# A four-layer transformer kernel: the first attention issues its products of probabilities and values for two chunks of keys at a time

## The chip, the cores and the metric

The kernel runs on one core of a Trainium2 chip. Its time is the time of one execution on the device in microseconds (us). The engines go by the names of the profile: PE is TensorE (matrix products; PEld its weight loads), ACT is ScalarE, DVE is VectorE, POOL is GpSimd, SP is SyncE, which issues most of the transfers.

## The reference

Four sublayers follow each other, each with a residual and a layer norm: softmax attention, a mixture of 64 experts, linear attention, a mixture of 8 experts. The change touches the first one:

```python
# x: 4 x 1024 x 256, 16 heads of 16
scores = jnp.einsum('bhqk,bhsk->bhqs', Q, K) / jnp.sqrt(jnp.asarray(dk, x.dtype))
mask = jnp.tril(jnp.ones((s, s), dtype=bool))
scores = jnp.where(mask, scores, jnp.asarray(-jnp.inf, scores.dtype))
attn = jax.nn.softmax(scores, axis=-1)
out = jnp.einsum('bhqs,bhsk->bhqk', attn, V)
...
x = _layernorm(x + _L0_attn_ref(x, L0_attn_WQ, L0_attn_WK, L0_attn_WV, L0_attn_WO), axis=-1)
x = _layernorm(x + _L0_ffn_ref(x, ...), axis=-1)
```

The experts' choice (the routing) works on the output of the first norm: logits, the best three of 64, a place in each expert's list of slots, and a scatter of the row to that place in memory.

## The kernel before

The attention is worked in 16 **sets**: a set is one sequence of 1024 positions and four heads (sequence `s // 4`, heads `s % 4`). Each set passes twice over its scores.

The *first pass* finds each query's maximum. It is cut into 38 **units** of at most 512 columns (`scores1`, L615, with L618 adding the mask on the diagonal). A unit goes into one of three PSUM banks, `a_aux`, and VectorE takes its maxima (`maxima`, L913) and gives the bank back. The maxima are transposed (`turn_max`, L628), negated and split into two bfloat16 rows (`make_rows`), and a transfer puts these rows behind the queries, so that the second product subtracts them by itself.

The *second pass* works on 12 **chunks** of up to 512 queries by 128 keys: chunks 0 to 3 are the first half of the queries (512, 384, 256 and 128 wide), 4 to 8 are 512 wide, and 9 to 11 have 384, 256 and 128. For each chunk TensorE makes the scores of two heads (`scores2`, L640, `u` = 0) and of the other two (`u` = 1). Each goes into a bank pair of its own, `a_ps`, from which ScalarE writes the exponentials into one of four buffers of `a_prob` (`exponentials`, L777). The next chunk's scores of the same `u` wait until that exponential is done. GpSimd cuts the diagonal chunks (`select`, L843). Then `values` (L654) multiplies the probabilities by the values, the four heads side by side in strips of 32 columns of the array, in float32, and adds up in `a_ps_o`. ScalarE copies the sums (`copy_o`, L784), TensorE transposes them (`turn_heads`, L662) and VectorE divides (`divide`).

The order of all this is one list, `plan`, made ahead of time; each engine goes through it and issues its part, and waits where a semaphore says so. `step_atoms(s)` writes the part of set `s`: the second pass of set `s`, with the first pass of set `s + 1` spread between its pieces by their columns (each piece of `work` carries a cost, and a unit is put in whenever the cost done calls for it). `LAG = 2` says by how many chunks the values stay behind the scores. The side work of a set is in `side_of`: projections of later positions (sets 0, 2, 3, 6, 7), the output projection of the sequence before (`turn_a` L671, `project_out` L680; sets 4, 8, 12 and 15), and the routing (`turn_y` L688, `logits` L698, `positions` L708; sets 5, 6, 9, 10, 13, 14). All of it uses the same three banks in one fixed turn. A projection (L594) has a longer way: ScalarE casts the result (L756), and VectorE takes the rest (`remainder`, L907) and gives the bank back.

The waits that the change bears on are these:

```python
if m:
    pe.wait_ge(exped, 2 * m + u - 1)          # scores2: the exponential that empties this bank
...
pe.wait_ge(exped, 2 * (N2 * s + n) + 2)       # values: both exponentials of the chunk
...
if m >= 4:
    act.wait_ge(used, m - 3)                  # exponentials: the values four chunks ago
```

Of the kernel before, what the change touches and what calls it, by code (L numbers as in the profile page):

```python
# [285 lines left out]
def layer_zero(nc, c, w, ew, ins, dram, tokens, gidx, gate):  # L286
# [6 lines left out]
    QT = CH // P  # L293
    HALVES = S // CH
    LAG = 2
# [14 lines left out]
    for q in range(QT, ST):  # L310
# [4 lines left out]
    pass2 = [(j, k, max(j * CH, k * P), (j + 1) * CH - max(j * CH, k * P))  # L315
             for j in range(HALVES) for k in range(QT * (j + 1))]
# [12 lines left out]
    def side_of(s):  # L329

        side = {n: [] for n in range(N2 + 1)}

        def put(places, atoms):
            for n, atom in zip(places, atoms):
                side[n].append(atom)

        b, g = divmod(s, G)
        for u, at in ((3, 0), (4, 2), (5, 3), (6, 6), (7, 7)):
            if s == at:
                put((2, 3, 4, 5, 6, 8, 9, 10), project_atoms(u))  # L340
        if b and g == 0:
            put((2, 3, 4, 5), out_atoms(2 * b - 2))
            put((7, 8, 9, 10), out_atoms(2 * b - 1))
        if b and g in (1, 2):
            put((2, 2, 3, 4, 8, 10, 12), choose_atoms(2 * b - 3 + g))
        if s == N - 1:
            put((9, 10, 11, 12), out_atoms(UNITS - 2))
        return side

    def step_atoms(s):  # L350

        ahead = s + 1 < N
        side = side_of(s)
        work = []
        for n in range(LAG, N2):
            w_ = pass2[n][3]
            work += [(("s2", s, n, u), 3 * w_) for u in range(2)]
            work += [(atom, 0) for atom in side[n]]
            if n == QT + LAG:
                work.append((("heads", s, 0), 512))  # L360
            work.append((("av", s, n - LAG), 2 * pass2[n - LAG][3]))
        tail = [("av", s, N2 - 2), ("av", s, N2 - 1)]
        if ahead:
            tail = [("s2", s + 1, 0, 0), ("s2", s + 1, 0, 1)] + tail + [("s2", s + 1, 1, 0), ("s2", s + 1, 1, 1)]
        tail.append(("heads", s, 1))
        plan, i, done, first = [], 0, 0, 0
        total, all_first = sum(cost for _, cost in work), sum(w_ + 60 for w_ in width)
        for atom, cost in work:
            plan.append(atom)
            done += cost  # L370
            while ahead and i < N1 and (first + (width[i] + 60) / 2) * total <= done * all_first:
                first += width[i] + 60
                plan.append(("p1", s + 1, i))
                i += 1
                if i == NLOW + 2:
                    plan.append(("max", s + 1, 0))
        if not ahead:
            return plan + tail + side[N2]
        plan += [("p1", s + 1, k) for k in range(i, N1)]
        return plan + tail[:2] + [("max", s + 1, 1)] + tail[2:] + side[N2]  # L380
# [5 lines left out]
    for s in range(N):  # L386
        plan += [("begin", s)] + step_atoms(s)
# [1897 lines left out]
```

## Time and profile before

| | |
|---|---|
| time, median of 3 executions | 2216.17 us (2212.28 to 2220.34) |
| the profiled execution | 2210.07 us, of which 2208.4 are the span of the core |
| TensorE busy | 1786.4 us, 81% of the span |
| VectorE, ScalarE, GpSimd busy | 939.2, 825.4 and 486.6 us |
| attention of the first layer | from about 60 us to 822 us of the span |

A matmul's end in the profile is modelled, and one matmul overlaps the next. So the distance from one start to the next says more than the duration, and an idle time of TensorE that is shown is a little shorter than the true one.

### The profile page before, as it was taken

What the parts mean: (1) busy time and instruction counts of PE and PEld (TensorE: products, weight loads), DVE (VectorE), ACT (ScalarE), POOL (GpSimd) and SP (SyncE); (2) the same over time, 40 slices, a digit from 0 to 9 for tenths busy, and PEclk for the clock granted to TensorE, in tenths of its full rate; (3) what the DMA queues carried; (4) which work ended last, traced back from release to release, by engine and by line L of the source; (5) the groups of instructions that cost most, each with busy time, mean ns of one, the idle gap of its engine ahead of it and who ended that gap; (6) DMA issues with size and microseconds to landing.
All of it is one profiled execution on the core that took longest, in us unless ns stands there. A gap on an engine that the chain in (4) does not pass through costs nothing. (4 is left out here: it accounts for less than half of the span.)

```text
span 2208.4 us, 36743 instructions
## 1 busy us (share of the span) xinstructions
PE 1786.4 (81%) x13152; PEld 1290.4 (58%) x13152; DVE 939.2 (43%) x2673; ACT 825.4 (37%) x1764; POOL 486.6 (22%) x580
## 2 busy tenths in 40 slices
PE   6489898896897882699999997278888865999970
PEld 3144343443433432699999996156666654999970
DVE  1457567755785755001101111357765541111117
ACT  3055446453554551233333332244344321333322
POOL 5021111330241243000000001644563322111110
PEclk9599999998999995899999999699999977999995
DMA  5927555663643320899999996444443205224006
GB/s 177 192 78 139 134 136 111 170 157 88 140 84 61 60 83 32 278 348 346 343 343 344 340 349 205 140 80 87 93 89 61 35 23 178 96 76 138 18 23 218
DMA packets 278475, 336.31 MB, mean 152 GB/s; under 512 B 24004, under 2 KB 242299, under 8 KB 277696
## 3 DMA queue, kind: packets, MB, share of 16 engines
q1 hardware_dynamic: 264128, 308.42, 49.8%
q0 software_dynamic: 14208, 26.06, 4.4%
q8 instruction: 84, 1.38, 0.3%
q14 instruction: 55, 0.45, 0.1%
HBM read 248.16 MB, written 90.60 MB: 153 GB/s over the span
## 5 line engine op out<-in xcount | busy, mean ns | idle before, releaser
L777 ACT ACTIVATE a_prob<-a_ps 128x1024 f32<-128x1024 f32 (+3 forms) x384 | 297.5, 812 | 323.9 <-PE a_ps L640 321.9
L615 PE MATMUL a_aux<-a_kop,a_qop 96*128 96x512 bf16 (+3 forms) x768 | 240.0, 349 | 56.7 <-DVE a_y L944 23.4
L913 DVE TENSOR_REDUCE a_mpart<-a_aux 128x1 f32<-128x512 f32 (+3 forms) x432 | 269.5, 661 | 36.7 <-PE a_aux L618 19.6
L1197 ACT ACTIVATE e_hT<-e_ps_h,ew_b 128x128 f32<-128x128 f32 x512 | 146.0, 368 | 311.6 <-PE e_ps_h L1173 311.5
L615 PEld LDWEIGHTS a_aux<-a_kop,a_qop 96*128 96x128 bf16 x768 | 76.9, 100 | 237.1 <-issue 96.6
L640 PE MATMUL a_ps<-a_qop,a_kop 98*128 98x512 bf16 (+3 forms) x768 | 189.4, 336 | 24.8 <-DMA a_qop<-a_mrow 23.1
L1706 POOL DMA_INDIRECT m_ans<-s_answers,k_gidx x96 | 91.6, 954 | 519.4 <-POOLq L2244 485.6
L843 POOL TENSOR_SCALAR_AFFINE_SELECT a_prob<-a_prob 128x512 f32<-128x512 f32 x128 | 82.0, 641 | 524.9 <-ACT a_prob L777 524.7
L1173 PE MATMUL e_ps_h<-e_xT,e_w 128*128 128x128 f32 x1536 | 179.4, 275 | 0.0
L1173 PEld LDWEIGHTS e_ps_h<-e_xT,e_w 128*128 128x128 f32 x1536 | 175.4, 192 | 0.1
L1149 PE MATMUL e_ps_y<-e_w,e_hT 128*128 128x256 f32 x768 | 173.5, 379 | 0.0
L654 PE MATMUL a_ps_o<-a_prob,a_val 128*32 128x512 f32 (+3 forms) x1536 | 166.1, 513 | 0.0
L2096 ACT ACTIVATE f_hT<-f_ps_h,ew_b 128x128 f32<-128x128 f32 x320 | 91.1, 368 | 189.5 <-PE f_ps_h L2078 189.5
L1149 PEld LDWEIGHTS e_ps_y<-e_w,e_hT 128*128 128x128 f32 x768 | 142.3, 190 | 17.4
L1215 DVE TENSOR_TENSOR e_ys<-e_ps_y,e_b 128x256 f32<-128x256 f32 x48 | 20.4, 425 | 305.1 <-PE e_ps_y L1149 305.1
L913 DVE TENSOR_REDUCE a_mlow<-a_aux 128x1 f32<-128x384 f32 (+3 forms) x176 | 105.2, 637 | 102.2 <-PE a_aux L618 99.4
L640 PEld LDWEIGHTS a_ps<-a_qop,a_kop 98*128 98x128 bf16 x768 | 65.8, 101 | 81.6 <-issue 20.7
L2078 PE MATMUL f_ps_h<-f_xT,f_w 128*128 128x128 f32 x960 | 112.1, 275 | 0.0
L2078 PEld LDWEIGHTS f_ps_h<-f_xT,f_w 128*128 128x128 f32 x960 | 109.6, 192 | 0.1
L2057 PE MATMUL f_ps_y<-f_w,f_hT 128*128 128x256 f32 x480 | 108.4, 379 | 0.0
L858 POOL DMA_INDIRECT s_slots<-a_y,a_sidx x96 | 94.4, 983 | 62.5 <-DVE a_sidx L1005 36.3
L618 PE MATMUL a_aux<-c_future,c_identb 128*128 128x128 bf16 x512 | 106.6, 232 | 0.0
(259 smaller groups left out, 2730.7 us busy)
## 6 DMA issues: line engine op xcount, KB each, us to landing
e_w<-w SPq DMA_DIRECT2D x96, 1024.0 KB, 8.4
ew_w<-w SPq DMA_DIRECT2D x36, 1024.0 KB, 7.9
a_qop<-s_qparts SPq DMA_DIRECT2D x192, 64.0 KB
a_kop<-s_kparts SPq DMA_DIRECT2D x96, 128.0 KB
f_w<-w SPq DMA_DIRECT2D x12, 1024.0 KB, 7.0
a_val<-s_values SPq DMA_DIRECT2D x16, 512.0 KB
s_slots<-a_empty SPq DMA_DIRECT2D x8, 1024.0 KB, 11.7
s_answers<-a_empty SPq DMA_DIRECT2D x8, 1024.0 KB, 13.1
```

The costliest lines, as they stand in the source:

```text
L615: mm = pe.matmul(dst, qop[p][0:KR, q // QT, h0 + h, (q % QT) * P:(q % QT + 1) * P], kop[p][0:KR, h0 + h, k0:k0 + kn], start=True, stop=not ...
L618: mm = pe.matmul(dst[:, kn - P:kn], c["identb"][:], c["future"][:], start=False, stop=True)
L640: mm = pe.matmul(ps_2[u][:, h, 0:wd], kop[p][:, 2 * u + h, k * P:(k + 1) * P], qop[p][:, j, 2 * u + h, q0 - j * CH:q0 - j * CH + wd], star ...
L654: mm = pe.matmul(ps_o[sl, o0:o0 + wd], val[s % NBUF][:, k, sl], prob[:, n % 4, h, 0:wd], start=(k == 0), stop=(k == QT * (j + 1) - 1))
L777: act.activation(prob[:, n % 4, 2 * u:2 * u + 2, 0:wd], ps_2[u][:, :, 0:wd], ACT.Exp, scale=DK ** -0.5).then_inc(exped, 1)
L858: pool.indirect_dma_start(dram["slots0"], bass.IndirectOffsetOnAxis(ap=sidx[u % 2][:, i, k:k + 1], axis=0), y[u % NR][:, i, :], None, boun ...
L913: aux.empty(dve.tensor_reduce(dst, ps[:, 0:nh * kn].rearrange("p (h k) -> p h k", h=nh), AX.X, ALU.max), ("p1", s, i))
L1149: mm = pe.matmul(ps_y[t][:], hT[t][:, f, :], w2[p][:, f, :], start=(f == 0), stop=(f == FT - 1))
L1173: mm = pe.matmul(ps_h[t][f // 4][:, f % 4, :], w1[p][:, k, f * P:(f + 1) * P], xT[t][:, k, :], start=(k == 0), stop=(k == DT - 1))
L1197: act.activation(hT[t][:, f, :], ps_h[t][f // 4][:, f % 4, :], ACT.Gelu, bias=b1[:, e, f:f + 1]).then_inc(gelu_done, 1)
L2057: mm = pe.matmul(ps_y[t][:], hT[t][:, f, :], w2[p][:, f, :], start=(f == 0), stop=(f == FT - 1))
L2078: mm = pe.matmul(ps_h[t][f // 4][:, f % 4, :], w1[p][:, k, f * P:(f + 1) * P], xT[t][:, k, :], start=(k == 0), stop=(k == DT - 1))
```

## The change

```diff
@@ -356,9 +356,10 @@
             w_ = pass2[n][3]
             work += [(("s2", s, n, u), 3 * w_) for u in range(2)]
             work += [(atom, 0) for atom in side[n]]
-            if n == QT + LAG:
+            if n == QT + LAG + 1:
                 work.append((("heads", s, 0), 512))
-            work.append((("av", s, n - LAG), 2 * pass2[n - LAG][3]))
+            if n % 2:
+                work += [(("av", s, k), 2 * pass2[k][3]) for k in (n - LAG - 1, n - LAG)]
```

The values of an even chunk (`av`) are no longer issued behind the scores of the chunk two further on, but one chunk later, together with those of the odd chunk. The values of the odd chunks stand where they stood, as do the last two of a set. The transposes of the first half (`heads`, 0) move one chunk back. No instruction is added or left out. On ScalarE, GpSimd and SyncE the order of instructions is the same as before; on VectorE only the division of the first half's heads moves against the maxima. The lines of the changed kernel stand one further down than those of before.

Three places show TensorE's order. The first is near the end of set 11, which has no side work of its own: the scores (L640) of chunks 10 (256 wide) and 11 (128 wide), the units of the first pass (`a_aux<-a_kop,a_qop` and `c_future`), and the values (L654) of chunks 8 (512) and 9 (384). Before:

```order
L640 MATMUL a_ps<-a_qop,a_kop 128x256 x2
L615 MATMUL a_aux<-a_kop,a_qop 128x512
L640 MATMUL a_ps<-a_qop,a_kop 128x256 x2
L615 MATMUL a_aux<-a_kop,a_qop 128x512
L618 MATMUL a_aux<-c_future,c_identb 128x128
L654 MATMUL a_ps_o<-a_prob,a_val 32x512 x4
...
L640 MATMUL a_ps<-a_qop,a_kop 128x128 x2
L615 MATMUL a_aux<-a_kop,a_qop 128x512
L618 MATMUL a_aux<-c_future,c_identb 128x128
L640 MATMUL a_ps<-a_qop,a_kop 128x128 x2
L654 MATMUL a_ps_o<-a_prob,a_val 32x384 x4
```

The same place in the changed kernel:

```order
L641 MATMUL a_ps<-a_qop,a_kop 128x256 x2
L616 MATMUL a_aux<-a_kop,a_qop 128x512
L641 MATMUL a_ps<-a_qop,a_kop 128x256 x2
L616 MATMUL a_aux<-a_kop,a_qop 128x512
L619 MATMUL a_aux<-c_future,c_identb 128x128
L641 MATMUL a_ps<-a_qop,a_kop 128x128 x4
L616 MATMUL a_aux<-a_kop,a_qop 128x512
L619 MATMUL a_aux<-c_future,c_identb 128x128
L655 MATMUL a_ps_o<-a_prob,a_val 32x512 x4
L616 MATMUL a_aux<-a_kop,a_qop 128x512
L619 MATMUL a_aux<-c_future,c_identb 128x128
L655 MATMUL a_ps_o<-a_prob,a_val 32x384 x4
```

The values of chunk 8 have moved behind all scores of chunk 11, whose two halves now follow each other; one unit stands between the two products of values.

The second place is chunk 9 of set 7, a set with projections: the projection (L594, `w_wk`), the values of chunk 6, the scores of chunk 9 (384 wide), and the projection of the values (L602). Before:

```order
L594 MATMUL a_aux<-a_xT,w_wk 128x512 x2
L654 MATMUL a_ps_o<-a_prob,a_val 32x512 x4
L615 MATMUL a_aux<-a_kop,a_qop 128x384
L618 MATMUL a_aux<-c_future,c_identb 128x128
L640 MATMUL a_ps<-a_qop,a_kop 128x384 x2
L615 MATMUL a_aux<-a_kop,a_qop 128x384
L618 MATMUL a_aux<-c_future,c_identb 128x128
L615 MATMUL a_aux<-a_kop,a_qop 128x512
L640 MATMUL a_ps<-a_qop,a_kop 128x384 x2
L615 MATMUL a_aux<-a_kop,a_qop 128x512
L602 MATMUL a_aux<-w_wv,a_xT 128x256 x4
```

The same place in the changed kernel:

```order
L595 MATMUL a_aux<-a_xT,w_wk 128x512 x2
L641 MATMUL a_ps<-a_qop,a_kop 128x384 x2
L616 MATMUL a_aux<-a_kop,a_qop 128x384
L619 MATMUL a_aux<-c_future,c_identb 128x128
L641 MATMUL a_ps<-a_qop,a_kop 128x384 x2
L616 MATMUL a_aux<-a_kop,a_qop 128x384
L619 MATMUL a_aux<-c_future,c_identb 128x128
L616 MATMUL a_aux<-a_kop,a_qop 128x512
L603 MATMUL a_aux<-w_wv,a_xT 128x256 x4
L655 MATMUL a_ps_o<-a_prob,a_val 32x512 x4
```

The values of chunk 6 have left the place between the projection and the third unit behind it (the 128x512 one), which takes the projection's bank again.

The third place is the first half of set 15, which has no first pass of a next set: scores of chunks 3 (128 wide) to 6, head transposes (L662), and the values. Before:

```order
L640 MATMUL a_ps<-a_qop,a_kop 128x128 x4
L654 MATMUL a_ps_o<-a_prob,a_val 32x384 x4
L640 MATMUL a_ps<-a_qop,a_kop 128x512 x4
L654 MATMUL a_ps_o<-a_prob,a_val 32x256 x4
L640 MATMUL a_ps<-a_qop,a_kop 128x512 x4
L654 MATMUL a_ps_o<-a_prob,a_val 32x128 x4
L640 MATMUL a_ps<-a_qop,a_kop 128x512 x4
L662 MATMUL a_aux<-c_ident,a_o_sb 128x128 x4
L654 MATMUL a_ps_o<-a_prob,a_val 32x512 x4
```

The same place in the changed kernel:

```order
L641 MATMUL a_ps<-a_qop,a_kop 128x128 x4
L655 MATMUL a_ps_o<-a_prob,a_val 32x512 x4
L655 MATMUL a_ps_o<-a_prob,a_val 32x384 x4
L641 MATMUL a_ps<-a_qop,a_kop 128x512 x8
L655 MATMUL a_ps_o<-a_prob,a_val 32x256 x4
L655 MATMUL a_ps_o<-a_prob,a_val 32x128 x4
L641 MATMUL a_ps<-a_qop,a_kop 128x512 x8
L663 MATMUL a_aux<-c_ident,a_o_sb 128x128 x4
L655 MATMUL a_ps_o<-a_prob,a_val 32x512 x8
```

Here the products of two chunks follow each other without anything between, and so do the scores of two chunks.

## Rows read from the trace of the kernel before

**Rows 1.** The page, its first line.

```profile
span 2208.4 us, 36743 instructions
```

**Rows 2.** The page, costliest groups: xcount | busy, mean ns | idle before.

```profile
L654 PE MATMUL a_ps_o<-a_prob,a_val 128*32 128x512 f32 (+3 forms) x1536 | 166.1, 513 | 0.0
```

**Rows 3.** TensorE's waits, 60 to 860 us: total, times, longest.

```profile
PE a_aux L615 <- DVE a_y L944: 23.4, 2, 14.8
...
PE a_aux L615 <- DVE a_mpart L913: 12.1, 32, 0.6
PE a_aux L628 <- DVE a_mhigh L917: 10.7, 16, 1.7
...
PE a_ps L640 <- ACT a_prob L777: 1.4, 5, 0.3
```

**Rows 4.** Windows: PE, PEld, DVE, ACT, POOL busy, PEclk, DMA; sets 11, 13, 15.

```profile
627.10:659.30 32.20, 30.33 (x235) 12.90 (x235) 27.93 (x59) 19.23 (x26) 16.78 (x20) 1.00 0.57 99
713.60:753.80 40.20, 34.70 (x277) 15.71 (x274) 34.12 (x93) 22.87 (x34) 5.20 (x9) 1.00 0.46 67
...
798.40:821.80 23.40, 22.14 (x167) 8.02 (x164) 4.72 (x17) 17.93 (x26) 16.93 (x20) 1.00 0.46 157
```

**Rows 5.** Timeline of TensorE, set 15: start, duration, instruction [idle before].

```profile
802.98 1.04 PE L640 MATMUL a_ps<-a_qop,a_kop 98*128 98x512 bf16 x4
...
804.77 0.61 PE L640 MATMUL a_ps<-a_qop,a_kop 98*128 98x512 bf16 x2 [0.18 <-ACT a_prob L777]
...
811.60 1.34 PE L640 MATMUL a_ps<-a_qop,a_kop 98*128 98x512 bf16 x4
...
816.16 0.61 PE L640 MATMUL a_ps<-a_qop,a_kop 98*128 98x256 bf16 x4
...
820.26 1.56 PE L654 MATMUL a_ps_o<-a_prob,a_val 128*32 128x384 f32 x24
```

**Rows 6.** Timeline of ScalarE, set 15.

```profile
803.69 3.77 ACT L777 ACTIVATE a_prob<-a_ps 128x1024 f32<-128x1024 f32 x4 [0.77 <-PE a_ps L640]
```

**Rows 7.** TensorE's waits, 821 to 900 us.

```profile
PE e_ps_x L1156 <- DMA e_xs<-s_slots: 35.3, 1, 35.3
```

**Rows 8.** Timeline of TensorE, set 11 from chunk 4 on.

```profile
634.35 0.59 PE L640 MATMUL a_ps<-a_qop,a_kop 98*128 98x512 bf16 x2
...
639.70 0.60 PE L640 MATMUL a_ps<-a_qop,a_kop 98*128 98x512 bf16 x2
...
647.16 0.60 PE L640 MATMUL a_ps<-a_qop,a_kop 98*128 98x512 bf16 x2
...
651.41 0.38 PE L615 MATMUL a_aux<-a_kop,a_qop 96*128 96x512 bf16 x1
651.72 1.07 PE L654 MATMUL a_ps_o<-a_prob,a_val 128*32 128x512 f32 x8
652.72 0.39 PE L615 MATMUL a_aux<-a_kop,a_qop 96*128 96x512 bf16 x1
652.95 0.38 PE L640 MATMUL a_ps<-a_qop,a_kop 98*128 98x256 bf16 x2
...
656.92 1.03 PE L640 MATMUL a_ps<-a_qop,a_kop 98*128 98x512 bf16 x4
```

**Rows 9.** Timeline of ScalarE, set 11, chunk 10.

```profile
653.43 1.09 ACT L777 ACTIVATE a_prob<-a_ps 128x512 f32<-128x512 f32 x2 [0.95 <-PE a_ps L640]
```

**Rows 10.** Timeline of VectorE, set 11.

```profile
653.15 1.89 DVE L913 TENSOR_REDUCE a_mpart<-a_aux 128x1 f32<-128x512 f32 x3 [0.33 <-PE a_aux L615]
```

**Rows 11.** Timeline of TensorE, set 7, chunk 9.

```profile
465.12 1.07 PE L654 MATMUL a_ps_o<-a_prob,a_val 128*32 128x512 f32 x8
...
467.64 0.39 PE L615 MATMUL a_aux<-a_kop,a_qop 96*128 96x512 bf16 x1 [0.57 <-DVE a_rest L907]
```

**Rows 12.** Windows in set 14, columns as in rows 4.

```profile
782.20:785.60 3.40, 2.20 (x14) 0.57 (x14) 3.33 (x8) 2.15 (x3) 0.14 (x1) 1.00 0.00 0
785.60:789.00 3.40, 3.40 (x16) 1.06 (x16) 2.17 (x5) 0.24 (x1) 1.48 (x2) 0.50 0.04 15
```

## Prediction

> **What bounds the kernel now.** I read the page first, then the waits of TensorE in the first layer's attention, then its timeline set by set. The execution's span is 2208.4 us [rows 1]. Attention lies between about 60 and 822 us. There TensorE works nearly without a break. Its products of probabilities and values wait for nothing at all: 1536 matmuls, 0.0 us of idle time before them [rows 2]. Nor do the second-pass scores wait for ScalarE's exponentials (1.4 us in five places); the three aux banks that VectorE empties cost 12.1 us in 32 places, and the transposition of the row maxima 10.7 us in 16 [rows 3]. So TensorE is the bound of sets 0 to 14, and every new wait on it lengthens the kernel. Set 15 has no next set to compute maxima for; there ScalarE is the bound: its exponentials stand back to back, four in 3.77 us [rows 4 to 6], with the copies of outputs between them. Behind set 15 comes one chain (output, routing, scatter), and the experts' first transpose waits 35.3 us for the slots to be scattered and read back [rows 7]. A microsecond in attention is therefore a microsecond of the kernel.
>
> **What is added and removed.** No instruction is; ScalarE, GpSimd and SyncE keep their order. TensorE's order changes, and VectorE's with it in the place of the head transposes. Three prices follow.
>
> *Change of matmul kind.* In the rows of set 11 a unit of 512 keys is followed by scores after 0.23 us (652.72 to 652.95), but by a product of values after 0.31 (651.41 to 651.72); the product itself takes 1.00 to the next unit, of which four passes of 512 columns, each as long as a unit's 0.22, are 0.88 [rows 8]. So entering costs 0.08 us and leaving 0.12. Counting unbroken groups of values in the two orders gives 11 in each of 15 sets and 10 in the last before, 10 and 5 after: 175 against 155. Only chunks 2 and 3 become neighbours in sets 0 to 14, since the planner drops a first-pass unit between the others. 20 groups by 0.20 us is 4.0 us saved. The Trainium skill, "TensorEngine Tiling (Array Packing)", section "Key Properties", says that a change of the tiling mode drains TensorE; the rows agree, with 0.20 us for the way in and out. By this rule alone the change would be a gain of those 4.0 us.
>
> *Scores without cover.* Scores of chunk n+1 overwrite the bank from which the exponential of chunk n reads. Before, a product of about 1.1 us stood between every two chunks' scores. Now nothing but first-pass units stands between an even chunk and the next odd one. In set 11, chunk 10: its first exponential starts 0.48 us after the scores (652.95 to 653.43) and two of them take 1.09 [rows 8, 9], so they end 1.03 (half of 1.09) and 1.57 after the scores' start; to TensorE add 0.06 (below). Before, chunk 11 followed after 2.3 us. Now one unit (0.22), the second scores (0.22) and a unit with mask (0.28) lie between, 0.94 with the first scores: chunk 11 stands about 0.2 us, and its second half about 0.4 more. The 0.06 is from set 15, where four exponentials of 1.02 us take 3.77, so 0.92 from one to the next; the first starts at 803.69 and would end at 804.71, and the scores that wait for it start at 804.77 [rows 5, 6].
>
> *Units without cover.* VectorE needs 0.63 us for a unit (three in 1.89, [rows 10]); TensorE issues one in 0.22, and three banks lie between. Six or so units now fall into two chunks' scores with no product among them, and the product pair afterwards gives VectorE time that TensorE no longer needs.
>
> **Set 11, the plain one, walked through with these prices.** Before, the scores of chunks 4, 6, 8, 10 and of the next set's chunk 0 start at 634.35, 639.70, 647.16, 652.95 and 656.92 [rows 8]. Chunks 4 and 5 (times from the start of 4's scores): units 5 to 12 lie in them; VectorE gets unit 5 at 0.85, takes 5 and 6 (384 columns, so 0.5 each) until 1.86 and 7, 8 and 9 until 3.77, and with 0.1 for the way back unit 12 can have 9's bank at 3.87. TensorE, with scores at 0.43 and units at 0.22 to 0.28, is there at 3.58: 0.3. The maxima's transpose needs unit 10's bank, 4.55, and TensorE is there at 4.1: 0.45. Less one saved change of kind and a wait that was there: +0.4. Chunks 6 and 7, counted likewise: the unit ahead of the head transposes 0.35, the transposes 0.3, less what was there: +0.25. Chunks 8 and 9: the exponentials of 8 start at 0.7 and take 1.94, so the second scores of 9 may start at 2.7; three scores and five units bring TensorE there at 2.45: +0.3 with a unit's wait of 0.05. Chunks 10 and 11: +0.55. The set's beginning gains 0.1. Together **+1.4 us**, and the same for set 1: 2.8.
>
> **Projection sets (0, 2, 3, 6, 7).** A projection fills an aux bank that comes back only after ScalarE's cast and VectorE's remainder, behind which VectorE's units queue. In set 7 TensorE stood 0.57 us at the next use of that bank, though the values of chunk 6 (from 465.12) and 0.8 us of scores and units had covered it [rows 11]. Now that product of 1.08 us comes later and the second scores of 0.33 (three quarters of 512 columns' 0.44) come in: 0.75 us more wait. Chunks 4 and 5 lose 0.4 the same way, 6 and 7 0.25; at chunk 10 the value projection covers everything (-0.1). **+1.3 each**, 6.5.
>
> **Choice sets (5, 9, 10, 13, 14).** VectorE is busy 34.1 of 40.2 us in set 13, against 27.9 of 32.2 in set 11 [rows 4], and from chunk 4 to 9 TensorE waits for it already. Waits for the exponentials vanish in those; what stays is that the products are not done while it waits, and VectorE waits a little at the end: +0.4 by chunk 8, +0.6 at 8 and 9, +0.2 at 10 and 11, -0.5 at the last maxima: **+0.7 each**, 3.5. **Output sets (4, 8, 12)** have transposes and projections in most places that would stand: **+0.5 each**, 1.5.
>
> **Set 15.** Before, its scores of chunks 4, 8 and 10 start at 802.98, 811.60 and 816.16, its last three products from 820.26 [rows 5]. Now both halves of chunk 3 wait for the exponentials of 2 (chunk 4 at 803.5). Then ScalarE starves: behind the second scores of an odd chunk come two products (1.96 us) before the next scores, and scores need 0.71 to reach ScalarE, while it has 1.94 us of work left; with one product it was just fed. That gives chunk 6 at 807.5, 8 at 813.1 (head transposes stand in the same place), 10 at 818.6, and the last product 3.2 us later than before: **+3.2**, the saved changes of kind within it.
>
> **Sum.** 2.8 + 6.5 + 3.5 + 1.5 + 3.2 = 17.5 us, net of the 4.0 saved. The profiled execution took 2210.07 us, 6 under the median of 2216.17 of the three runs; its own time would become 2227.6, and at the median's level 2233.7. I say **2233**. Bounds: if all new waits lie under waits that are there, -4.0 (2212); if all of sets 0 to 14 pay as set 11 does, 15 x 1.4 + 3.2 = +24 (2240).
>
> **Rivals.**
> *Nothing stands.* The waits are absorbed by the DMA and VectorE waits that are there (23.4 us in two places for the residual, [rows 3]) and the changes of kind are saved: 2212 to 2220. For it: those two stalls come from loads issued at a set's end and swallow what the same set lost before them. Against: they touch the first five chunks of sets 8 and 12 only. 0.2. The rule of the Trainium skill on tiling modes, quoted above, ends here too.
> *Faster.* VectorE gets an extra product's time ahead of the last maxima: 1.07 us of values now stand between units 35 and 36, and the 10.7 us of waits for the transposition at the sets' ends [rows 3] shrink. In choice sets I took 0.5 of about 0.8 us; if that held in all 15 (7.5 us) and the scores never stood, with the 4.0 it would be -11.5, 2205. It decides only if exponentials and units cost less than 0.2 us a set. 0.12.
> *The clock.* In 782.2 to 785.6 us TensorE was busy 2.2 of 3.4 us, waiting for VectorE, and the next 3.4 us ran at a granted 0.50, that is 1.2 GHz [rows 12]; such a stretch costs up to 1.7 us. New short waits in sets 7, 11 and 15 may bring more: six on top of the sum are +10, 2243. The Trainium skill, "TensorE: Matmul & The Clock Gate", section "A second HAM failure mode: psum-queue depth-cycling", tells of a kernel whose clock swung through short idles between matmul groups; set 13, where TensorE is busy 34.7 of 40.2 us, kept a mean of 1.00 [rows 4], so I don't put it first. 0.18.
>
> **How the numbers follow.** The forecast has 0.5, by itself 2223 to 2242. A difference under 0.3% (6.6 us) is about what a measurement of this kernel cannot tell from none. Forecast and clock are slower, 0.68; "nothing stands" is the same, 0.2; faster 0.12. The range that leaves out 2 in 10 goes from 2210 (inside the second case) to 2249 (clock at its worst, +33).
>
> **What would show it.** After the change the waits of TensorE's second-pass scores for a_prob should be about 10 to 20 us instead of 1.4, at chunks 3, 9 and 11, and those of first-pass units and head transposes for VectorE should grow by 5 or more; the way into the values should still cost 0.08 us; set 11 should be about 1.4 us longer and set 15 3.2. I am wrong if the scores still never wait, if the sets' lengths are unchanged, or if set 15 keeps its 23.4 us.

## The result, and the profile after

The changed kernel takes 2231.3 us (median of 10 runs, 2218.79 to 2241.85), the kernel before, run beside it, 2216.37 (10 runs): ratio 1.0075, 95% interval 1.0049 to 1.01. The forecast was 2233. The profiled execution took 2231.88 us. One execution among those of the experiments, of 8162.35 us (all values later, below), is left out of its ratio.

The page of after: the span, and the products of values [rows 2], which still wait for nothing.

```profile
span 2230.2 us, 36743 instructions
...
L655 PE MATMUL a_ps_o<-a_prob,a_val 128*32 128x512 f32 (+3 forms) x1536 | 162.8, 515 | 0.0
```

TensorE's waits from 60 to 860 us, after, to set against [rows 3]:

```profile
PE a_aux L616 <- DVE a_y L945: 23.1, 2, 14.2
...
PE a_aux L616 <- DVE a_mpart L914: 14.5, 47, 0.5
PE a_aux L629 <- DVE a_mhigh L918: 10.1, 16, 1.7
...
PE a_ps L641 <- ACT a_prob L778: 5.5, 14, 0.8
PE a_aux L629 <- DVE a_mlow L914: 4.9, 14, 0.4
PE a_aux L616 <- DVE a_rest L908: 4.3, 10, 1.4
```

Two lines of the same view of before, for the last two kinds:

```profile
PE a_aux L628 <- DVE a_mlow L913: 1.2, 5, 0.3
...
PE a_aux L615 <- DVE a_rest L907: 0.6, 1, 0.6
```

Three waits have grown: units for VectorE's maxima (12.1 to 14.5, and at the transposition of the first maxima, `a_mlow`, from 1.2 to 4.9), scores for exponentials (1.4 to 5.5), and units for the bank behind a projection's remainder (`a_rest`, 0.6 to 4.3). The stalls for the residual and the last maxima, which were to swallow the loss or shrink, stand.

The windows of [rows 4], now from the end of one set's last values to the end of the next's: sets 11 and 15 before, then sets 11, 13 and 15 after.

```profile
627.07:659.34 32.27, 30.40 (x236) 12.97 (x236) 27.93 (x59) 19.27 (x26) 16.81 (x20) 1.00 0.57 98
...
798.44:821.82 23.38, 22.12 (x164) 7.98 (x164) 4.72 (x17) 17.93 (x26) 16.89 (x20) 1.00 0.47 157
```

```profile
639.45:673.08 33.63, 31.09 (x235) 12.74 (x236) 27.82 (x59) 18.90 (x26) 16.74 (x20) 1.00 0.54 94
...
726.85:769.12 42.27, 36.30 (x273) 16.48 (x274) 34.31 (x93) 22.75 (x34) 5.07 (x8) 0.96 0.44 63
...
810.25:836.92 26.67, 21.96 (x164) 8.69 (x164) 4.71 (x17) 17.68 (x26) 16.68 (x20) 1.00 0.40 138
```

Set 11 lasted 32.27 us before and 33.63 after, both at full clock; set 15 23.38 and 26.67: there TensorE's busy time has hardly changed (22.12 and 21.96), and what has come in is idle time (1.3 to 4.7 us). Set 13 drew a stretch at half clock (0.96). Attention ended at 821.82 us and ends at 836.92: 15.1 us later, the whole difference of the medians (14.9). The wait of the experts behind it is what it was, 35.2 us after 35.3 [rows 7]. The profiled run is longer by another 6.7 us, which lie in the linear attention at 1413 to 1810 us of before; the code there is the same, and it ran about 20 us more at half clock in this execution.

TensorE in set 11 after, at the place of [rows 8]:

```profile
666.11 0.38 PE L641 MATMUL a_ps<-a_qop,a_kop 98*128 98x256 bf16 x2
...
667.25 0.29 PE L641 MATMUL a_ps<-a_qop,a_kop 98*128 98x128 bf16 x2
667.73 0.28 PE L641 MATMUL a_ps<-a_qop,a_kop 98*128 98x128 bf16 x2 [0.20 <-ACT a_prob L778]
...
668.23 1.07 PE L655 MATMUL a_ps_o<-a_prob,a_val 128*32 128x512 f32 x8
...
669.60 0.85 PE L655 MATMUL a_ps_o<-a_prob,a_val 128*32 128x384 f32 x8
...
670.67 0.59 PE L641 MATMUL a_ps<-a_qop,a_kop 98*128 98x512 bf16 x2
```

The scores of chunk 11 have lost the product ahead of them, and their second half waits 0.20 us for the exponential. From chunk 10's scores to the next set's it took 3.97 us and takes 4.56: +0.59, where the forecast had +0.55.

In set 7 the unit that takes the projection's bank [rows 11] now reads

```profile
473.26 0.39 PE L616 MATMUL a_aux<-a_kop,a_qop 96*128 96x512 bf16 x1 [1.35 <-DVE a_rest L908]
```

and stands 1.35 us instead of 0.57: +0.78, forecast +0.75. TensorE and then ScalarE in set 15, as in [rows 5, 6]:

```profile
817.14 0.60 PE L641 MATMUL a_ps<-a_qop,a_kop 98*128 98x512 bf16 x2 [0.74 <-ACT a_prob L778]
818.06 0.60 PE L641 MATMUL a_ps<-a_qop,a_kop 98*128 98x512 bf16 x2 [0.31 <-ACT a_prob L778]
818.60 0.86 PE L655 MATMUL a_ps_o<-a_prob,a_val 128*32 128x256 f32 x16
819.38 1.11 PE L641 MATMUL a_ps<-a_qop,a_kop 98*128 98x512 bf16 x4
...
823.19 1.92 PE L655 MATMUL a_ps_o<-a_prob,a_val 128*32 128x512 f32 x16
825.05 1.04 PE L641 MATMUL a_ps<-a_qop,a_kop 98*128 98x512 bf16 x4
```

```profile
820.16 3.83 ACT L778 ACTIVATE a_prob<-a_ps 128x1024 f32<-128x1024 f32 x4
825.75 3.40 ACT L778 ACTIVATE a_prob<-a_ps 128x1024 f32<-128x1024 f32 x4 [1.75 <-PE a_ps L641]
```

ScalarE's four exponentials of chunks 6 and 7 end at 823.99; the next scores stand behind two products (823.19, 1.92 us) and start at 825.05, so it idles 1.75 us.

**Set by set.** Some sets fell on a stretch at half clock (granted 0.50, 1.2 GHz) in one run and not in the other. If each us at 0.50 is counted as a half, the sets have grown by:

| sets | each | sum | forecast |
|---|---|---|---|
| plain 1, 11 | 0.88, 1.36 | 2.2 | 2.8 |
| projection 0, 2, 3, 6, 7 | 0.98, 1.53, 0.96, 0.37, 1.73 | 5.6 | 6.5 |
| choice 5, 9, 10, 13, 14 | 0.50, 0.50, -0.40, 0.40, 1.61 | 2.6 | 3.5 |
| output 4, 8, 12 | 0.54, 0.68, -0.53 | 0.7 | 1.5 |
| last 15 | 3.29 | 3.3 | 3.2 |
| all | | 14.4 | 17.5 |

The half-clock stretches of these sets cost 60.7 us before and 61.4 after; 14.4 + 0.7 are the 15.1. (Set 10, for one: 41.78 us with one stretch of 3.41, 44.79 with 10.24 us of them: 40.07 against 39.67.)

How far such a count can be trusted, two experiments below tell. In the kernel with the change in the last set alone, sets 0 to 14 have the order of before; single sets come out between -0.6 and +0.4 us off, all 15 together -0.7. In the one with only the heads later, which costs nothing, it is -1.4 to +0.6, and -1.9 for all 16. So the small figures of choice and output sets say little one by one.

The same count can be made of whole executions, as time x granted clock. For the change its mean over 10 runs is 2005.8 us; for the kernel before, in the groups of 11 to 30 runs that stood beside the experiments, 1991.5 to 1993.0 (each mean to within 0.8 to 1.4 us). That is 13 to 14 us more, as in the table, and the clock has no part in it.

### The profile page after: what moved, and what is told of

It is laid out like the page before. It is cut to its first block and busy times, and to the rows that moved or that the text cites. A ratio compares the mean times of both kernels' runs of the same rounds, so it can differ in the third digit from the quotient of the medians.

```text
span 2230.2 us, 36743 instructions
## 1 busy us (share of the span) xinstructions
PE 1797.0 (81%) x13152; PEld 1300.2 (58%) x13152; DVE 942.4 (42%) x2673; ACT 818.0 (37%) x1764; POOL 486.6 (22%) x580
## 5 line engine op out<-in xcount | busy, mean ns | idle before, releaser
L616 PE MATMUL a_aux<-a_kop,a_qop 96*128 96x512 bf16 (+3 forms) x768 | 237.3, 348 | 61.7 <-DVE a_y L945 23.1
L641 PE MATMUL a_ps<-a_qop,a_kop 98*128 98x512 bf16 (+3 forms) x768 | 184.6, 334 | 31.1 <-DMA a_qop<-a_mrow 25.0
## 6 DMA issues: line engine op xcount, KB each, us to landing
s_slots<-a_empty SPq DMA_DIRECT2D x8, 1024.0 KB, 11.8
```

The source lines that it names most:

```text
L616: mm = pe.matmul(dst, qop[p][0:KR, q // QT, h0 + h, (q % QT) * P:(q % QT + 1) * P], kop[p][0:KR, h0 + h, k0:k0 + kn], start=True, stop=not ...
L641: mm = pe.matmul(ps_2[u][:, h, 0:wd], kop[p][:, 2 * u + h, k * P:(k + 1) * P], qop[p][:, j, 2 * u + h, q0 - j * CH:q0 - j * CH + wd], star ...
```

## The experiments

All were run beside the kernel before; ratios are against it. The diffs are against the change, unless said otherwise. "At full clock" means the counts above, by sets or by whole executions, in which a us at half clock is a half.

**The last set alone.** `n == QT + LAG + 1` and the pairs hold only where no next set is; the rest is as before.

```diff
-            if n == QT + LAG + 1:
+            if n == QT + LAG + (not ahead):
...
-            if n % 2:
+            if ahead:
+                work.append((("av", s, n - LAG), 2 * pass2[n - LAG][3]))
+            elif n % 2:
```

> The change in set 15 alone; sets 0 to 14 keep the order of before. My theory (scores that nothing covers starve ScalarE in the last set, and wait for it): set 15 ends 3.2 us later than in the kernel before, and its second-pass scores wait some 5 us for the exponentials; sets 0 to 14 unchanged. Time 2216 to 2221, ratio about 1.0015. Rival 'all of it is the last set, the rest is the level of the runs': the whole difference of some 15 us, ratio 1.007. Rival 'the last set costs nothing of its own': ratio 1.000 and the last product of set 15 as early as before.

2222.53 us, ratio 1.0016 (0.9994 to 1.0038). Its set 15, and its scores' waits in that set:

```profile
800.56:827.24 26.68, 21.96 (x164) 8.69 (x164) 4.71 (x17) 17.68 (x26) 16.90 (x20) 1.00 0.42 141
```

```profile
PE a_ps L643 <- ACT a_prob L780: 4.2, 9, 0.8
```

26.68 against 23.38: +3.30. The last set's price stands by itself, and is nearly a quarter of the 14.4. The ratio alone would not show it, since its interval holds 1; the trace does, and at full clock the runs are 2.9 us longer (1995.9 for 1993.0).

**Only the heads later.** The `heads` condition of the change, the values as before.

```diff
-            if n % 2:
-                work += [(("av", s, k), 2 * pass2[k][3]) for k in (n - LAG - 1, n - LAG)]
+            work.append((("av", s, n - LAG), 2 * pass2[n - LAG][3]))
```

> Only the transposition of the head maxima stands one chunk later; every product of values stays where it was before. My theory (the price lies in the scores and units that have lost their cover): ratio 1.000, at most 0.001 either way. Rival 'the later head transposes delay VectorE's work for the next set': a third of the difference or more, 5 us, ratio 1.002 or above.

2220.6 us, ratio 0.9994 (0.998 to 1.0008). The moved transposes cost nothing that shows.

**All values later, but singly.**

```diff
-            if n % 2:
-                work += [(("av", s, k), 2 * pass2[k][3]) for k in (n - LAG - 1, n - LAG)]
-        tail = [("av", s, N2 - 2), ("av", s, N2 - 1)]
+            if n > LAG:
+                work.append((("av", s, n - LAG - 1), 2 * pass2[n - LAG - 1][3]))
+        tail = [("av", s, N2 - 3), ("av", s, N2 - 2), ("av", s, N2 - 1)]
```

> Every product of values stands one chunk later than before, but singly, one between each two chunks' scores, so that lateness is had without pairs. My theory (the cover between scores is what was lost, not the time at which the values come): 2214 to 2219, ratio 0.999 to 1.001, and no waits of second-pass scores for exponentials beyond a few us. Rival 'the values come late: buffers of probabilities come free later and the set's tail with three products is longer': ratio 1.005 or above, 10 us or more.

2223.27 us, ratio 1.001 (0.9988 to 1.0032): the ratio is at the upper end of what was expected, and the interval excludes the rival's 1.005. Of TensorE's waits (60 to 880 us):

```profile
PE a_aux L616 <- DVE a_mpart L914: 14.4, 41, 0.7
...
PE a_aux L629 <- DVE a_mlow L914: 4.9, 14, 0.4
...
PE a_ps L641 <- ACT a_prob L778: 2.4, 8, 0.4
...
PE a_aux L616 <- DVE a_rest L908: 0.6, 1, 0.6
```

As a kernel's time, then, this order costs much less than the change. But it is not free, and the ratio hides how much: its runs drew less half clock ((1 - granted clock) x time 222.6 us in the mean, 226.4 beside it). At full clock they are 8.0 us longer (2001.0 for 1993.0), and by the trace the 16 sets grew by 10.4 us, where the change's grew by 14.4. My theory holds in part only. What pairs add of their own is seen where the waits differ: scores for exponentials (2.4 us for the change's 5.5), the bank behind a remainder (0.6 for 4.3), set 15 (24.12, +0.74 for +3.29) and set 11 (32.65, +0.38 for +1.36). The units' waits for VectorE's maxima have grown just as in the change (14.4 and 4.9 us; there 14.5 and 4.9), so they do not need pairs. Both orders have one thing in common there: the first product of a set comes behind the scores of chunk 3, and those of chunk 2 have none behind them; whether that is the reason was not tried. The choice sets grew as much here as in the change (2.8 us in all, 2.6 there). How the 14.4 us divide between lateness and pairs was not settled.

**No unit between the two products of a pair.**

```diff
+            paired = atom[0] == "av" and atom[2] % 2 == 0
-            while ahead and i < N1 and (first + (width[i] + 60) / 2) * total <= done * all_first:
+            while ahead and not paired and i < N1 and (first + (width[i] + 60) / 2) * total <= done * all_first:
```

> The change, with no first-pass unit between the two products of a pair in sets 0 to 14: 95 unbroken groups of values instead of the 155 of the change (175 before). If a change of matmul kind costs 0.20 us for the way in and out as the rows of set 11 have it, 60 groups fewer are 12 us less than the change: 2219 to 2223, ratio 1.001 to 1.003. If a unit that stood between two products now waits in a row of others for VectorE, part of that is given back: 2224 to 2228. Rival 'a change of kind costs nothing that the set's length shows': 2231 or above, ratio 1.0065 or more.

2236.97 us, ratio 1.0071 (1.0043 to 1.0099), as slow as the change; I expected a gain of 12 us against it, or at least of 3. Set 14, here and in the change (windows, columns as in [rows 4]):

```profile
776.55:817.59 41.04, 34.09 (x274) 16.14 (x274) 33.97 (x87) 22.68 (x33) 17.00 (x21) 1.00 0.09 33
```

```profile
769.12:810.25 41.13, 34.88 (x273) 15.73 (x274) 34.53 (x87) 22.66 (x33) 17.35 (x21) 1.00 0.10 33
```

With four groups fewer TensorE is busy 0.79 us less here and the set is only 0.09 shorter. In sets 2 and 11 busy time fell by 0.36 and 0.18, so it is no clean measure of the price. Starts are: a product of 512 columns by itself holds TensorE 1.00 us to the next start [rows 8], two in a row 1.86 (823.19 to 825.05 above). That is 0.14 less than twice 1.00, and with the 0.08 of one way in about 0.22, near the prediction's 0.20. The price of a change of matmul kind is real, and here it is given back. Of this kernel's waits (as in [rows 3]):

```profile
PE a_aux L617 <- DVE a_mpart L915: 21.1, 60, 0.7
...
PE a_aux L630 <- DVE a_mhigh L919: 15.3, 16, 1.7
```

Units that no longer have a product between them wait for VectorE, 6.6 us more than in the change, and the last maxima another 5.2: the 12 us. At full clock even more is given back: the sets are 5.4 us longer than the change's, the runs 6.5 (2012.3 for 2005.8). The Trainium skill, "TensorEngine Tiling (Array Packing)", section "Key Properties", says that a change of tiling mode drains TensorE; the starts agree, with about 0.2 us a group, but no length here became shorter by it.

**Light work, in pairs.** If scores and units pay because what they wait for has lost its cover, lighter work must make the price go. Three pairs, each before and after: half the columns of VectorE's maxima left out, half the columns of ScalarE's exponentials (from the ninth chunk on) left out, and both. Both lines stand alike in the kernel before and in the change.

```diff
-                aux.empty(dve.tensor_reduce(dst, ps[:, 0:nh * kn].rearrange("p (h k) -> p h k", h=nh), AX.X, ALU.max),
+                aux.empty(dve.tensor_reduce(dst, ps[:, 0:nh * kn].rearrange("p (h k) -> p h k", h=nh)[:, :, 0:kn // 2], AX.X, ALU.max),
```

```diff
-                wd = pass2[n][3]
+                wd = pass2[n][3] // (2 if m >= 8 else 1)
```

> The kernel before, with VectorE's maxima of the first pass taken over the first half of each unit's columns only (half of that work is left out). It is the base for lm_after. TensorE should no longer wait for units: 2195 to 2212. Set 11 should lose its 1.4 us wait at the unit behind the last maxima.

> The change with the same half of the maxima left out. My theory in two parts: VectorE's units take back the larger part of the 15 us, so that with light maxima the change costs 2 to 7 us against lm_before (the scores' waits for exponentials, 3.2 us of set 15, less 4 us of saved changes of kind); in set 11 about +0.3 us instead of +1.38, in set 15 still +3.3. Rival 'the exponentials are all of it': +13 or more, set 11 still +1.2 or more. Rival 'lateness of the values': +13 or more as well.

> The kernel before, with ScalarE's exponentials from the ninth chunk on taken over the first half of each chunk's columns only (half of that work is left out, the rest of the probabilities is stale). It is the base for le_after: set 15, which ScalarE bounds, gets shorter by 3 to 5 us, the other sets stay: 2210 to 2217.

> The change with the same half of the exponentials left out. My theory: set 15 loses its +3.3 (to within 0.5 us, or a small gain), the 5.5 us of scores' waits for exponentials vanish, VectorE's units stay: 7 to 11 us slower than le_before, set 11 +0.8 to +1.0 instead of +1.38. Rival 'VectorE is all of sets 0 to 14': set 11 still +1.38, 12 us slower. Rival 'the exponentials are all of it': within 3 us of le_before, set 11 +0.3 or less.

> The kernel before with both kinds of covered work cut: half the columns of VectorE's maxima and, from the ninth chunk on, half the columns of ScalarE's exponentials are left out. It is the base for lb_after: about 2168 to 2175.

> The change with both halves left out. With light maxima alone set 11 still paid +0.88 us, now at scores that wait for exponentials; with light exponentials alone +0.91, at units that wait for VectorE. If each of the two waits steps in where the other is removed, taking both away must remove the price: set 11 -0.3 to +0.1 us, set 15 within 0.3 of its base, and what is left stands in the projection sets behind the remainders' bank: -4 to +6 us against lb_before, ratio difference under 0.003. Rival 'something of the new order itself costs, such as values that come late or the clock': +10 us or more, set 11 still about +0.9.

Medians and ratios, and from the traces the growth of a set from before to after (sets 2, 11 and 15 at full clock in all; "all" counts half-clock time as a half, as above); the last column is the growth of the runs' mean at full clock (good to 4 us for light maxima, to 2.5 for the rest):

| work | before, after (us) | ratios | set 11 | set 15 | set 2 | all sets | runs at full clock |
|---|---|---|---|---|---|---|---|
| full | 2216.37, 2231.3 | 1, 1.0075 | 1.36 | 3.29 | 1.53 | 14.4 | 13 to 14 |
| light maxima | 2172.58, 2189.67 | 0.9794, 0.9875 | 0.88 | 3.53 | 1.80 | 16.5 | 20.6 |
| light exponentials | 2211.16, 2223.93 | 0.9969, 1.0038 | 0.92 | -0.01 | 1.36 | 14.1 | 11.8 |
| both light | 2155.57, 2169.78 | 0.974, 0.9783 | -0.08 | -0.01 | 1.52 | 8.0 | 7.4 |

The single sets answered as expected but for set 11 under light maxima (+0.88; I had written +0.3). The two bases with light maxima came out lower than expected (2172.58 us for 2195 to 2212, 2155.57 for 2168 to 2175). Nor did the sums come out: light maxima alone was to leave 2 to 7 us and left 17, light exponentials 7 to 11 and left 13, both -4 to +6 and left 14 by medians, 9.5 by ratios (0.0043 of 2217). My expectations subtracted a wait from the price; but TensorE, no longer held up by the one, comes earlier to the next. With light maxima, before and after:

```profile
PE a_ps L640 <- ACT a_prob L777: 1.4, 5, 0.3
...
PE a_aux L615 <- DVE a_rest L907: 1.1, 1, 1.1
```

```profile
PE a_aux L616 <- DVE a_rest L908: 6.9, 10, 1.8
PE a_ps L641 <- ACT a_prob L778: 5.9, 16, 0.8
```

These two waits grew by 10.3 us here and by 7.8 in the change, so some of the price has moved to them. What makes up the rest of the 16.5 was not found.

With both light, sets 11, 14 and 15 before and after:

```profile
586.89:617.83 30.94, 29.67 (x235) 13.13 (x236) 19.24 (x59) 12.62 (x26) 16.66 (x21) 1.00 0.59 103
704.96:740.25 35.29, 32.81 (x273) 16.23 (x274) 25.74 (x87) 15.74 (x33) 16.79 (x21) 1.00 0.11 38
740.25:763.47 23.22, 21.30 (x165) 8.43 (x164) 4.64 (x17) 11.26 (x26) 16.59 (x20) 1.00 0.48 159
```

```profile
595.13:625.99 30.86, 29.63 (x236) 13.16 (x236) 19.38 (x59) 12.63 (x26) 16.86 (x21) 1.00 0.58 103
713.96:749.30 35.34, 32.88 (x274) 16.09 (x274) 25.63 (x87) 15.54 (x33) 17.07 (x21) 1.00 0.11 38
749.30:772.51 23.21, 21.38 (x164) 8.76 (x164) 4.64 (x17) 11.56 (x26) 16.69 (x20) 1.00 0.47 159
```

Plain, choice and last sets have no price left, and the output sets 0.2 us in all. What remains, 8.5 us, is in the five projection sets (2.1, 1.5, 2.2, 1.2, 1.5), where the waits for `a_rest` are 4.4 us after 0.6. So the order of the change costs nothing there once VectorE and ScalarE are quick, which says that the price there is their work come into the open. The rival of a fixed cost of the new order had +10 us and set 11 at +0.9: the medians' 14 us look like it, set 11 and the runs at full clock (7.4 us) do not.

**Both light, pairs everywhere but in the projection sets.**

```diff
+            single = s in (0, 2, 3, 6, 7)
-            if n == QT + LAG + 1:
+            if n == QT + LAG + (not single):
...
-            if n % 2:
+            if single:
+                work.append((("av", s, n - LAG), 2 * pass2[n - LAG][3]))
+            elif n % 2:
```

> The change with both halves left out, but with the order of before in the five sets with projections (0, 2, 3, 6, 7), where the last pair of runs still paid 7.9 us in all. If that remainder is the bank behind the remainders of the projections, it vanishes with the pairs there: those five sets as long as in lb_before to within 0.5 us (stretches at half clock apart, 1.7 us each), the other sets as in lb_after, 2155 to 2161, ratio 0.973 to 0.977. Rival 'the paired sets pass lateness on to the sets behind them': the five sets keep 3 us or more of the 7.9, ratio 0.978 or above.

Ratio 0.9757 (0.972 to 0.9794), median 2165.88 us, above the 2155 to 2161 expected. By the traces sets 2, 6 and 7 are within 0.25 us of the base (41.07, 51.35, 48.72 against 41.07, 51.33, 48.94), sets 0 and 3 0.5 and 0.7 longer, half-clock time counted as a half; the `a_rest` waits are back at 0.6, and all sets together have 1.3 us left of the 8.0. The medians cannot tell the three kernels apart, the runs at full clock can: 1947.0 us for the order of before with both light, 1954.4 with pairs everywhere, 1946.1 here.

**A version meant to gain.** Before, TensorE waits 10.7 us for the last maxima [rows 3]. If a product is worth what it covers, their transposition belongs behind the set's last two products (diff against the kernel before):

```diff
-        return plan + tail[:2] + [("max", s + 1, 1)] + tail[2:] + side[N2]
+        return plan + tail[:4] + [("max", s + 1, 1)] + tail[4:] + side[N2]
```

> Not the change: the kernel before, with the last transposition of row maxima of a set moved behind the set's last two products of values, so that these 2.2 us stand between it and the last unit. If a product of values is worth what it covers, the waits for the combined maxima in sets 0 to 14 (9 us of the 10.7) vanish and nothing else moves: 2206 to 2210, ratio 0.996. Rival 'TensorE reaches the next set's units earlier and waits for VectorE there': 2214 to 2217, ratio 0.999 to 1.0005.

2226.95 us, ratio 1.0047 (1.0024 to 1.0069): slower, against both expectations. Its waits:

```profile
PE a_ps L640 <- ACT a_prob L777: 5.9, 20, 0.3
...
PE a_aux L628 <- DVE a_mhigh L917: 2.4, 2, 1.5
```

The wait aimed at fell from 10.7 to 2.4. Half of that came back one step later, as the next scores' wait for the exponentials (1.4 to 5.9). Counting half-clock time as a half, sets 1 to 15 are 3.3 us shorter than before, but their half-clock stretches cost 46.1 us instead of 35.8. Set 5 was free of them before; here two windows of it, columns as in [rows 4]:

```profile
361.84:365.25 3.41, 2.21 (x14) 0.68 (x16) 3.34 (x8) 2.15 (x3) 0.25 (x1) 1.00 0.00 0
365.25:368.66 3.41, 3.41 (x15) 0.97 (x12) 2.10 (x5) 0.41 (x1) 0.39 (x1) 0.50 0.00 0
```

That is the pattern of [rows 12]. Over its 12 runs (1 - granted clock) x time has a mean of 236.5 us (clock 0.894), over the 17 of before 225.2 (0.898): 11 us more, as much as it lost. At full clock it is 2.1 us shorter (1989.3 for 1991.5), so the idea may gain a little, and the clock takes more. What made the clock fall more often wasn't tried.

## Why the prediction was right

The forecast of 2233 us and its mechanism held: cover was removed, and the work of VectorE and ScalarE that it hid came into the open. Of the single terms some were right and some too large, and the waits for loads moved both ways; that the sum came so near owes something to chance.

- *TensorE is the bound of sets 0 to 14, nearly without a break.* Too strong. Of the 762 us of attention TensorE was idle 117 already. With half the maxima left out the kernel before is 43 us faster, set 5 36.10 us instead of 40.17: in the choice sets VectorE was part of the bound. The forecast survived because it took little for those sets.
- *Change of matmul kind, 4.0 us saved.* The size is right (about 0.22 us a group by the starts), its worth is not shown: with both kinds of work light set 11, which has one group fewer, gained 0.08 us, and 60 groups fewer gained nothing.
- *Scores without cover.* In set 15 right to 0.1 us (3.29 for 3.2), shown by that set alone and by its vanishing with light exponentials. Chunks 6 and 8 start 9.13 and 14.80 us into the set, where the forecast had 9.1 and 14.7 (807.5 and 813.1, less 798.44). In the plain sets right too: 0.5 us in set 11, in two places. Elsewhere too large: the scores' waits are 5.5 us, not 10 to 20; 4.2 of them are in set 15, 0.5 each in sets 1 and 11, 0.3 in set 0 as before, and the other 12 sets show none. They show none with half the maxima left out either, so it is not the units waiting ahead of the scores that cover them there; what does was not tried. In set 11 scores and units together are right (1.36 for 1.4), since each stands in where the other is taken away.
- *Units without cover.* Grown by as much as the 5 us that were named: 2.4 at first-pass units, 3.7 at the transposition of the first maxima and 0.9 at the head transposes. But the reason given, two chunks' scores with no product among them, is not needed: with all values later and singly the first two grow as much.
- *Projection sets.* Mechanism shown (set 7 0.78 for 0.75; with both kinds of work light the price goes when their pairs go), 5.6 us for 6.5. The wait behind the remainder is 3.7 of the 5.6. A long queue of units in VectorE, which the prediction named there, is not needed for it: with that queue's columns halved it is as large (4.4 after 0.6).
- *The sum.* 17.5 for 14.4 and 0.7 of clock. The difference is spread over choice, output and projection sets, hardly more than the count by sets can tell apart, and I can name only part of it: the load that set 3 waits for swallowed 2.1 us (`a_xin`, 8.5 to 6.4 us in all), while the waits for the rows of maxima (`a_qop`) took 1.9 more (23.1 to 25.0).
- *Rivals.* "Nothing stands" falls: the residual's stalls are 23.1 us for 23.4. "Faster" falls: the last maxima's waits are 10.1 for 10.7, 0.6 less where the choice sets alone were to gain 2.5. "The clock" falls for this change: 0.7 us in attention, and over the runs (1 - granted clock) x time is 225.6 us, for 225.2 to 226.4 before.

## What to carry to other kernels

A product that waits for nothing may still be paying for its place, as cover for what stands after it; before moving it, count for each neighbour what is not ready when it has gone. Several waits at one place are not a sum: in set 11, with one taken away, the engine arrived earlier at the next, and the price went only when both were gone. Fewer changes of matmul kind, at 0.2 us each, bought nothing here, because the waits behind them grew. And where the clock varies from run to run, compare two orders at full clock too: a price of 8 us looked like 0.1% of the time.

## What had not been expected of the hardware

The spread between runs of one kernel is mostly the clock: of 30 runs of the kernel before, the fastest (2209.93 us) had a mean granted clock of 0.901, the slowest (2232.28) 0.894. What the lower level cost, (1 - clock) x time, is 219 against 237 us, 18 of the 22 us between them; time x granted clock lies within 9 us for all 30 (1990.1 to 1999.3). And a rearrangement that takes waits away can lose clock: the version with the last transposition moved lost 11 us to it. The Trainium skill, "TensorE: Matmul & The Clock Gate", section "A second HAM failure mode: psum-queue depth-cycling", tells of a kernel whose clock swings through short idles between matmul groups; the two windows of set 5 agree with it. But the sum of idle time does not tell which kernel is hit: TensorE idled 117.1 us of attention before, 127.8 in the change, which lost 0.7 us more to the clock there, and 113.6 in the version meant to gain, which lost 10 more.
